# Smaller first LayerNorm groups and eight row buffers, norms and logits earlier in attention, pairs mixed by ScalarE and GpSimd, in an eight-core FFN-attention-FFN kernel

**Profiler page.** How to read it: one execution, slowest core, us unless ns; L and a number is a source line. 1 busy time by engine, 2 the same in 40 slices (tenths; PEclk the granted TensorE clock), 3 DMA queues, 4 the chain that set the end, 5 groups by cost and what they waited for, 6 DMA issues and landing times.

```text
span 1822.0 us, 26530 instructions; the slowest of 8 cores (1744.4 to 1822.0 us)
## 1 busy us (share of the span) xinstructions
PE 1578.0 (87%) x8634; PEld 752.4 (41%) x8634; DVE 823.4 (45%) x1387; ACT 580.4 (32%) x800; POOL 544.4 (30%) x569
## 2 busy tenths in 40 slices
PE   2598989879898998799999869899888899899786
PEld 1243444434443443334445434344443444344332
DVE  2468524233232322756547645963223323232178
ACT  3430222213232232155655644013222233233100
POOL 1002444424444452022210000034543455454100
PEclk9799999989998999999999989999998999999898
DMA  9724997976638558863240004559989746678895
GB/s 257 137 58 85 197 186 158 161 171 118 153 82 156 129 120 187 195 195 119 60 77 7 30 31 98 105 112 200 186 189 186 158 106 112 127 132 170 165 333 221
DMA packets 88321, 258.27 MB, mean 142 GB/s; under 512 B 38776, under 2 KB 38776, under 8 KB 73856
## 3 DMA queue, kind: packets, MB, share of 16 engines
q0 software_dynamic: 69616, 197.85, 55.5%
q1 hardware_dynamic: 16272, 50.34, 7.6%
q10 hardware_dynamic: 2304, 8.39, 1.4%
HBM read 726.22 MB, written 66.06 MB: 435 GB/s over the span
## 4 chain that ended last, share of the span: by engine, by line
PE 69%; DMA 9%; DVE 7%; issue 6%; ACT 4%; another core or an unknown queue 3%; ACTq 1%; POOL 1%; DVEq 0%; POOLq 0%; SPq 0%
PE pb L413 10%; PE pb L474 9%; PE pb L463 9%; PE pb L429 8%; PE pb L496 7%; PE pb L487 7%; DMA wst<-We,wli 7%; PE pb L565 3%; PE pb L600 3%; PE pb L534 3%; PE pb L547 2%; PE pb L383 2%; DVE x_sb L1050 2%; DMA xg<-xnd,gat 1%
## 5 line engine op out<-in xcount | busy, mean ns | idle before, releaser
L1260 POOL DMA_INDIRECT wst<-We,wli x276 | 274.5, 994 | 374.2 <-ACT y L683 155.6
L1050 DVE SCALAR_TENSOR_TENSOR x_sb<-pb,wts,x_sb 128x512 f32<-128x512 f32 x480 | 331.4, 744 | 116.7 <-PE pb L413 107.8
L673 ACT ACTIVATE sg<-pb 128x512 bf16<-128x512 f32 x222 | 132.5, 597 | 525.1 <-PE pb L463 335.9
L413 PE MATMUL pb<-slab,hTs 128*128 128x512 bf16 x960 | 244.8, 387 | 21.2 <-DVE x_sb L1050 15.0
L429 PE MATMUL pb<-wst,hT_r 128*128 128x512 bf16 x752 | 198.2, 411 | 72.7 <-DVE hT_r L1070 32.9
L463 PE MATMUL pb<-xnT,slab 128*128 128x512 bf16 x1024 | 249.2, 387 | 5.3 <-ACT xnT L652 3.9
L474 PE MATMUL pb<-xnT,slab 128*128 128x512 bf16 x1024 | 246.3, 384 | 6.7 <-DVE hTx L1077 6.5
L683 ACT ACTIVATE y<-pb 128x512 f32<-128x512 f32 x188 | 112.1, 597 | 262.9 <-PE pb L429 228.8
L1077 DVE TENSOR_TENSOR hTs<-sg,pb 128x512 bf16<-128x512 bf16 x120 | 82.3, 686 | 250.9 <-PE pb L474 194.9
L487 PE MATMUL pb<-wst,xgT 128*128 128x512 bf16 x752 | 181.7, 385 | 15.1 <-DMA wst<-We,wli 14.8
L1070 DVE COPY hT_r<-pb 128x512 bf16<-128x512 bf16 x94 | 39.9, 425 | 327.3 <-PE pb L395 161.8
(11 more groups left out here) (148 smaller groups left out, 1400.9 us busy)
## 6 DMA issues: line engine op xcount, KB each, us to landing
yp<-ypair SPq DMA_DIRECT2D x64, 512.0 KB, 11.3
slab<-Ws POOLq DMA_DIRECT2D x48, 512.0 KB, 11.4
x_sb<-x_in ACTq DMA_DIRECT2D x16, 512.0 KB, 20.3
xnd<-xn SPq DMA_DIRECT2D x32, 256.0 KB, 4.7
out<-x_sb SPq DMA_DIRECT2D x16, 512.0 KB, 8.5
wst<-We POOLq DMA_DIRECT2D x6, 1024.0 KB
wst<-We,wli POOLq DMA_INDIRECT x276
wk<-Wa POOLq DMA_DIRECT2D x1, 2048.0 KB, 15.9
```

Source lines behind the costliest of these rows:

```text
L413: m = e.matmul(pb[2 + q % 4][:, :], hid(f, p, hc)[:, (o // 2) * 128:(o // 2) * 128 + 128], w[:, 2, hc * 1024 + (o % 2) * 512: hc * 1024 + ...
L673: e.activation(sg[:, i % 2, :], pb[0][:, :], AF.Silu).then_inc(a_sg, 1)
L1050: e.scalar_tensor_tensor(xs, pb[2 + q % 4][:, :], wts[:, 2, t:t + 1], xs, op0=ALU.mult, op1=ALU.add).then_inc(d_ad, 1)
L1260: e.indirect_dma_start(out=wst[s][:, c, :], out_offset=None, in_=We[c][:, :], in_offset=bass.IndirectOffsetOnAxis(ap=wli[:, j:j + 1], axis=0),
```

**Starting point.**

| | before |
|---|---|
| time, median of 3 | 1813.54 us (1809.14 to 1962.2) |
| profiled execution, its time | 1823.5 us |
| its span, slowest core (core 1) | 1822.0 us (fastest core 1744.4) |
| TensorE busy | 1578.0 us, 87% |
| VectorE, ScalarE, GpSimd busy | 45%, 32%, 30% |
| mean granted TensorE clock, core 1 | 0.951 |

**Computes.**

```python
x = x + 0.5 * ffn(layernorm(x))      # FFN1
x = x + attention(layernorm(x))
x = x + 0.5 * ffn(layernorm(x))      # FFN2, same weights as FFN1

def ffn(xt):                          # xt [2048, 1024]
    gates = softmax(xt @ Wg.T)        # 16 experts
    scores, inds = top_k(gates, 2);  scores /= scores.sum(-1)
    h = silu(xt @ We_gate[e].T) * (xt @ We_up[e].T)       # hidden 512, per expert
    y = sum(scores[k] * (h @ We_down[e].T) for the 2 chosen e)
    shared = silu(xt @ Ws_gate.T) * (xt @ Ws_up.T) @ Ws_down.T   # hidden 2048
    return y + sigmoid(xt @ Wsg.T) * shared

def attention(xt):                    # linear, 16 heads of 64, feature map elu + 1
    KV = sum_s K[s] V[s]^T;  Z = 1 / (Q . sum_s K[s] + 1e-6)
    return (Q KV Z) @ Wo.T + bo
```

**Patch.** Opening of FFN1: the LayerNorm groups are 2, 2, 4, 4, 4 tiles in place of 4, 4, 4, 4; `xn` has eight buffers there in place of four; the first four transpositions go to PSUM banks 2 to 5 of their own; the x loads are issued by SyncE's queue, not by ScalarE's; the statistics and norms of later tiles are spread among the units (norms 6, 7 behind the first and second half of unit (0, 0), and so on); the second slab load waits for x tile 3. Attention: ScalarE's norm of a FFN2 tile goes ahead of the copy of another tile's `xnT` and of `OT`, and the logits of two blocks move ahead of the Q matmuls. Tail of FFN2: the two halves of a pair are scaled on ScalarE, in place, added on GpSimd, and their sum is added to x by one VectorE instruction, in place of two VectorE instructions per tile; the tiles sit at other points of the tail.

```diff
-LN_GRP = (4, 2, 4)
+LN_GROUPS = ([(0, 2), (2, 4), (4, 8), (8, 12), (12, 16)], [(t, t + 2) for t in range(0, 16, 2)],
+             [(t, t + 4) for t in range(0, 16, 4)])
 COMBINE = [
...
-    {(P[1].S[7, 0], 4): [0], (P[1].S[7, 1], 2): [1], (P[1].S[7, 1], 4): [2, 3], (P[1].S[6, 2], 2): [4],
-     (P[1].S[6, 2], 4): [5, 6], (P[1].S[7, 2], 4): [7, 8], (P[1].S[6, 3], 2): [9], (P[1].S[6, 3], 4): [10, 11],
-     (P[1].S[7, 3], 4): [12, 13]},
+    {(P[1].S[7, 1], 4): [0, 1], (P[1].S[6, 2], 2): [2], (P[1].S[6, 2], 4): [3], (P[1].S[7, 2], 2): [4, 5, 6],
+     (P[1].S[7, 2], 4): [7, 8, 9], (P[1].S[6, 3], 2): [10], (P[1].S[6, 3], 4): [11],
+     (P[1].S[7, 3], 2): [12, 13], (P[1].S[7, 3], 4): [14, 15]},
+SCALE = {(P[1].S[7, 1], 0): [0, 1], (P[1].S[7, 1], 1): [2, 3], (P[1].S[6, 2], 0): [4, 5], (P[1].S[6, 2], 1): [6, 7],
+         (P[1].S[7, 2], 0): [8, 9], (P[1].S[7, 2], 1): [10], (P[1].S[6, 3], 0): [11], (P[1].S[6, 3], 1): [12, 13],
+         (P[1].S[7, 3], 0): [14, 15]}
-        xn = [sb(f"xn{j}", [128, D], BF16, o_y + 2048 * j) for j in range(4)]
+        xn = [sb(f"xn{j}", [128, D], BF16, o_y + 2048 * j) for j in range(8)]
 # TensorE
-                e.wait_ge(a_ln, i)
+                if i > 4:
+                    e.wait_ge(a_ln, i)
+                pt = ln_bank(i)      # banks 2..5 for i < 4, then bank 6
 # attention, per tile t
                 num(t)
+                if t in (10, 14):
+                    e.wait_ge(a_ot, t)
+                    logits(FFN2, (t - 10) // 4)
...
                 if t >= 6:
                     e.wait_ge(a_ln, 2 * NTT + t - 5)
-                if t in (10, 14):
-                    logits(FFN2, (t - 10) // 4)
-                    e.wait_ge(d_lc, 5 + (t - 10) // 4)
 # ScalarE, norm
-                if i >= 4:
+                if l == LN_F1 and t >= 8:
+                    e.wait_ge(e_ln, i - 7)
+                    e.wait_ge(s_x1[t % 8], 16)
+                if l != LN_F1:
                     e.wait_ge(e_ln, i - 3)
-                if l == LN_F1 and t >= 4:
-                    e.wait_ge(s_xnd[slot(t)], 16 * (t // 4))
 # ScalarE, FFN
+            def scale_pairs(f, n, hc):
+                for t in SCALE.get((n, hc), []) if f == FFN2 else []:
+                    e.wait_ge(s_yp[t % NYP[f]], 32 * yp_count(f, t))
+                    e.wait_ge(d_g, f * NGATE + G_W)
+                    for k in range(2):
+                        e.activation(yp[t % NYP[f]][:, k, :], yp[t % NYP[f]][:, k, :], AF.Copy,
+                                     scale=wts[:, k, t:t + 1]).then_inc(a_mx, 1)
...
                     silu(i)
                     aux(f, n, 0)
+                    if first and b < 3:
+                        norm(LN_F1, 4 * b + 6)
                     if kind == "S":
                         aux(f, n, 1)
+                        if first and b < 3:
+                            norm(LN_F1, 4 * b + 7)
                         y_copy(f, n - 1)
+                        scale_pairs(f, n, 0)
                         silu(i + 1)
+                        scale_pairs(f, n, 1)
...
-                    if f == FFN1 and kind == "S" and a == 0 and b < 2:
-                        std(LN_F1, b + 2)
-                        for t in range(4 * b + 8, 4 * b + 12):
-                            norm(LN_F1, t)
+                    if first and b < 2:
+                        std(LN_F1, b + 3)
+                        norm(LN_F1, 4 * b + 8)
+                        norm(LN_F1, 4 * b + 9)
 # ScalarE, opening
-            for t in range(NTT):
-                e.dma_start(x_sb[:, t, :], x_in[t * 128:(t + 1) * 128, :]).then_inc(s_x[t], 16)
             e.wait_ge(p_set, CONSTS)
-            std(LN_F1, 0)
-            for t in range(4):
-                norm(LN_F1, t)
-                if t:
-                    ln_copy(LN_F1, t - 1)
-            ln_copy(LN_F1, 3)
-            std(LN_F1, 1)
-            for t in range(4, 8):
-                norm(LN_F1, t)
+            for b in range(2):
+                std(LN_F1, b)
+                for t in (2 * b, 2 * b + 1):
+                    norm(LN_F1, t)
+                for t in (2 * b, 2 * b + 1):
+                    ln_copy(LN_F1, t)
+            std(LN_F1, 2)
+            norm(LN_F1, 4)
+            norm(LN_F1, 5)
             ffn(FFN1)
 # ScalarE, attention, per tile t
+                if t >= 5:
+                    norm(LN_F2, t - 5)
                 if t >= 6:
                     ln_copy(LN_F2, t - 6)
...
-                if t >= 5:
-                    norm(LN_F2, t - 5)
 # VectorE
             def combine(f, t):
                 i = f * NTT + t
+                if f == FFN2:
+                    e.wait_ge(p_mx, t + 1)
+                    e.wait_ge(d_ad, added[f][t // 4])
+                    e.tensor_tensor(x_sb[:, t, :], x_sb[:, t, :], yp[t % NYP[f]][:, 0, :], op=ALU.add).then_inc(d_cb, 1)
+                    mixed[f] = i + 1
+                    return
...
                     hidden(f, n, 0)
+                    if f == FFN1 and a == 0 and b < 2:
+                        stats(LN_F1, 4 * b + 8)
+                        stats(LN_F1, 4 * b + 9)
...
-                        for t in range(4 * b + 8, 4 * b + 12):
-                            stats(LN_F1, t)
-                        scales(LN_F1, b + 2)
+                        stats(LN_F1, 4 * b + 10)
+                        stats(LN_F1, 4 * b + 11)
+                        scales(LN_F1, b + 3)
...
-                if f == FFN2:
-                    combine(f, 14)
-                    combine(f, 15)
                 add_shared(f, NU - 1, 0, 8)
 # GpSimd
             shared(slab, s_sl, 0, 0)
-            shared(slab, s_sl, 0, 1)
...
+            e.wait_ge(s_x[3], 16)
+            shared(slab, s_sl, 0, 1)
...
             ffn(FFN2)
+            for t in range(NTT):
+                pair = yp[t % NYP[FFN2]]
+                e.wait_ge(a_mx, 2 * t + 2)
+                e.tensor_tensor(pair[:, 0, :], pair[:, 0, :], pair[:, 1, :], op=ALU.add).then_inc(p_mx, 1)
 # SyncE, ahead of the stores of xn
+            for t in range(NTT):
+                e.dma_start(x_sb[:, t, :], x_in[t * 128:(t + 1) * 128, :]).then_inc(s_x[t], 16)
```

More of the change, by code:

```diff
@@ L30 @@
 LN_F1, LN_AT, LN_F2 = 0, 1, 2
-LN_GRP = (4, 2, 4)
-LN_G0 = (0, 4, 12)
+LN_GROUPS = ([(0, 2), (2, 4), (4, 8), (8, 12), (12, 16)], [(t, t + 2) for t in range(0, 16, 2)],
+             [(t, t + 4) for t in range(0, 16, 4)])
+LN_G0 = (0, 5, 13)
 SCRATCH = 4096
@@ L221, in build @@
         s_wg = sem("wg_loaded")
-        s_xnd = [sem(f"xn_stored{j}") for j in range(4)]
+        s_x1 = [sem(f"xn1_stored{j}") for j in range(8)]
+        s_x2 = [sem(f"xn2_stored{j}") for j in range(4)]
         s_w = [[sem(f"w{s}{c}_loaded") for c in range(3)] for s in range(NSTR)]
@@ L236, in build @@
         p_bo = sem("o_bias_added")
+        p_mx = sem("pair_summed")
+        a_mx = sem("pair_scaled")
         e_ln = sem("xn_transposed")
@@ L298, in lg_bank @@
         def lg_bank(f, b):
-            return 6 if f == FFN2 and b < 2 else 7
+            return (6, 0, 7, 7)[b] if f == FFN2 else 7
         def of_stream(j):
@@ L311, in yp_count, with slot, xnd_stored, ln_bank @@
             return t // 4 + 1 if f == FFN1 else (4 if t % 8 < 4 else 0) + t // 8 + 1
-        def slot(j):
-            return j % 4
+        def slot(l, t):
+            return t % 8 if l == LN_F1 else t % 4
+        def xnd_stored(e, f):
+            for sm in (s_x1, s_x2)[f]:
+                e.wait_ge(sm, (32, 64)[f])
+        def ln_bank(i):
+            return pb[2 + i][:, :].bitcast(BF16) if i < 4 else pT6
+        def ln_group(l, t):
+            return [b for b, g in enumerate(LN_GROUPS[l]) if g[0] <= t < g[1]][0]
         def slab_of(f, g):
@@ L327, in ln_tile @@
                 e.wait_ge(a_xn, i + 1)
-                e.wait_ge(a_ln, i)
+                if i > 4:
+                    e.wait_ge(a_ln, i)
+                pt = ln_bank(i)
                 for kc in range(NC):
-                    m = e.transpose(pT6[:, kc * 128:(kc + 1) * 128], xn[slot(t)][:, kc * 128:(kc + 1) * 128],
+                    m = e.transpose(pt[:, kc * 128:(kc + 1) * 128], xn[slot(l, t)][:, kc * 128:(kc + 1) * 128],
                                     ident[:, :])
@@ L612, in _ @@
                     e.wait_ge(a_ot, t)
+                    if t == 10:
+                        e.wait_ge(d_lc, 5)
                     ln_tile(LN_F2, t - 6)
@@ L625, in _ @@
             e.wait_ge(a_rq, 32)
+            e.wait_ge(d_lc, 6)
             ffn(FFN2)
@@ L631, in std @@
             def std(l, b):
-                s = slice(LN_GRP[l] * b, LN_GRP[l] * b + LN_GRP[l])
+                s = slice(*LN_GROUPS[l][b])
                 e.wait_ge(d_mv, l * NTT + s.stop)
@@ L638, in norm @@
                 i = l * NTT + t
-                e.wait_ge(d_rs, LN_G0[l] + t // LN_GRP[l] + 1)
-                if i >= 4:
+                e.wait_ge(d_rs, LN_G0[l] + ln_group(l, t) + 1)
+                if l == LN_F1 and t >= 8:
+                    e.wait_ge(e_ln, i - 7)
```

(42 more changed lines are left out.)

**Predicted.** The prediction took TensorE to bound the kernel in its long middle, left alone, with gains at three ends where it waits: 22 + 5 + 5 = 32 us off 1813.5, so 1782 us, range 1762 to 1800.

**Outcome.** Faster: a run takes 2.4% less time than it did.

| | before | changed |
|---|---|---|
| time, median | 1811.34 us | 1765.80 us |
| ratio of the times, 95% interval | | 0.9755 (0.9715 to 0.9795) |
| profiled execution, its time and span | 1823.5, 1822.0 us | 1764.55, 1763.0 us |
| TensorE busy | 1578.0 us (87%) | 1572.5 us (89%) |
| VectorE, ScalarE, GpSimd busy | 823, 580, 544 us | 817, 614, 588 us |

45.5 us faster, 2.45%; the forecast was 1782 us within 1762 to 1800. TensorE's work is the same to 6 us: it waits less. Executions in which one die ran at a lower clock, one of each kernel here, are left out of every comparison.

The account below looks back on a forecast made before the run.

Parts of the forecast that it names:

- two of three terms: Gains forecast for the three ends where TensorE waits: opening 22 us, attention 5 us, tail 5 us.
- The worst and best cases: Cases behind the range 1762 to 1800 us: opening worth 12 to 32 us, tail 5 us lost to 12 us gained.
- Opening, 22 us forecast: FFN1's opening: first silu near 30 us instead of 46.5, 16 us; 6 us more of TensorE's idle time in later groups.
- The DMA engines as what may hold the opening back: Opening: DMA share of 1.01 between 20 and 40 us might hold back the 6 us forecast for the later groups.
- Attention, 5 us forecast: Attention, 1060 to 1100 us: TensorE busy 28 of 40 us; a 1.2 us norm leaves several tiles' path, 5 us.
- Tail, 5 us forecast: FFN2's tail: less VectorE work, but pairs cannot come faster, scalings precede silus, first combination a unit later; 5 us gained.
- VectorE loses 20 us of work: Tail: VectorE loses one of two 1.28 us instructions per tile, 16 x 1.28 = 20 us of its work.
- The way to slower: Tail: ScalarE, blocked on pairs ahead of silus, stalls TensorE unit after unit and outweighs the opening's gain: 1820 us.

**Why the prediction came out right, and which steps missed.**

The main cause of the 45.5 us is the earlier opening of FFN1, the largest of three gains with 20.3 us; putting the opening back alone brought the first gather of rows from 152.4 to 173.4 us and the kernel to between 1780.6 and 1796.8 us. Attention's Q part gave 12.5 us, the tail of FFN2 10.0 us. The time, 1765.8 us, lay inside the range of 1762 to 1800 us, near its lower edge, because two of three terms were too small. (The worst and best cases that were named for the range, an opening of 12 to 32 us and a tail of 5 us lost to 12 gained, sum to 1801.5 and 1764.5 us.)

- **Opening, 22 us forecast, 20.3 measured.** The size was right, and so was its split: 16 us up to the first silu and 6 us behind it were forecast, 14.6 and 5.7 measured in the median core. The account was only half right: it named the x loads' issue on ScalarE first, then buffers and groups. With the loads issued by ScalarE again the first silu came 5 us later, but the opening was 154.3 us, where three kernels with the changed opening had 148.9 to 152.9 us; the later start was mostly made up before the first gather, and loads and row stores on one queue had let the stores land after 27 us in place of 10. With this queue the eight row buffers are needed: with four of them the changed kernel's opening was back at 172.7 us, as ScalarE stood 17.6 us in front of a norm ahead of the first silu in its program. In the kernel before, where loads and stores had queues of their own, eight buffers alone gave 6.3 us and took away waits for stores of 4 to 6 us. The rest needs the buffers together with the small first groups, the PSUM banks, the later slab load and the spread of statistics; these were not tried apart.
- **The DMA engines as what may hold the opening back.** They were busy to 1.03 from 25 to 50 us in the changed kernel as well, and the table load of the first silu started at 29 us all the same.
- **Attention, 5 us forecast, 12.5 measured. This step failed by size.** The forecast had the right stretch, TensorE idle for 12 of 40 us at a clock of 0.84, but took 5 us for a norm of 1.2 us that leaves the path of several tiles. What counts is the wait that ends with it: TensorE waited 14.1 us for norms, up to 4.7 us at a time, because the norm stood behind a copy that itself waited for the attention rows' transposition. With the norms put back the Q part took 158.5 us, so 7.0 us are theirs. The move of the logits had no term in the sum at all; 5.5 us are left for it by difference, and TensorE had waited 4.8 us for their copies. With fewer waits the clock at the end of the stage rose from 0.86 to 1.00.
- **Tail, 5 us forecast, 10.0 measured. Also too small.** The forecast said that the pairs cannot come faster and that ScalarE's scalings and the later places would cost. ScalarE did wait for pairs (11.9 us on core 7), and GpSimd's addition took 2.84 us in the median and not 2.1, but neither cost enough to show. What the forecast left out is what the old places cost: before, VectorE mixed four tiles back to back for 10.4 us at the very end, and TensorE stood idle for 7.5 us ahead of its last matmuls, whose PSUM banks waited for the additions behind. With the pairs mixed by VectorE at the new places the tail took 102.6 us, against 107.8 before and 97.8 with the change: half of the gain is the places, half the engines on top of them.
- **VectorE loses 20 us of work.** This was wrong. It lost 3.3 us of busy time (40.46 to 37.13 us): the addition that is left took 2.48 us in the median, beside GpSimd's additions, and 1.21 us at least. The tail still shortened by 4.8 us with the new engines, as TensorE's waits in it fell from 11.1 to 6.6 us (core 7); why they fell although VectorE was busy for nearly as long is not shown.
- **The way to slower**, ScalarE blocked on pairs ahead of the silus and TensorE stalled unit after unit, happened once on the slowest core: one wait of 3.6 us for a silu (0.3 to 3.0 us in all on the others).

Open: what the groups of two, the banks and the spread bring one by one, whether four buffers would do with the loads on ScalarE's queue, the logits put back alone, and whether the tail would do as well with ScalarE scaling and VectorE adding twice, without GpSimd; none of these was tried.

**What to carry to other kernels.**

Price a reordering by the wait that it removes, read from who waited for whom, and not by the length of the instruction moved. An instruction in an in-order engine that waits for a store holds everything behind it, so look for a buffer whose release stands ahead of the first critical instruction; but check what the next limit is, since the buffers alone brought a third of the opening's gain here. When cores differ by tens of us in a stage that the change does not touch, measure the touched stages on every core between fixed instructions: differences of 5 us are readable there that the slowest core's time hides. Learn the noise from kernels in which a stage is the same: here its median differed by up to 2 us in the tail and the Q part, and by 4 us in the opening (148.9 to 152.9 us).

**What the runs showed of the hardware.**

- A VectorE addition of two SBUF tiles of 128x1024 f32 took 1.21 us where it began ahead of GpSimd's and up to 3.38 us beside GpSimd additions; GpSimd's took 2.35 us at least and up to 3.41 us. Multiply-adds of 128x512 with one operand in PSUM kept their 0.74 us through the same stretch (0.753 us at most). In the kernel without GpSimd's additions VectorE's multiply-adds on tiles of 128x1024 took 1.28 us each and none was longer than 1.29 us. Scaling a 128x1024 tile on ScalarE took 1.13 to 1.15 us.
- Row stores issued behind the x loads on one queue landed after 27.3 us in the median (core 5), on a queue of their own after 9.6 us, while the loads' own 20 us did not change. On the shared queue, but with four row buffers, so that fewer stores were issued right behind the loads, they landed after 16.3 us.
- Sixteen loads of 512 KB hold the engine that issues them for 15 to 20 us (15.6 us on ScalarE, 14.8 us on SyncE), although one issue takes 0.4 us at least.
